# A graph network's attention stage rearranged, and its node rows loaded six to a partition

**Profile.** One profiled execution on the slowest core, in us unless ns is written; L12 is line 12 of the kernel. 1 busy time (PEld: TensorE's weight loads), 2 busy tenths in 40 slices (PEclk: granted clock), 3 DMA queues, 4 the chain that ended last, 5 costly groups with the idle time before them and its releaser, 6 DMA issues. The chain is left out here.

```text
span 1681.2 us, 26583 instructions
## 1 busy us (share of the span) xinstructions
PE 1419.0 (84%) x6450; PEld 1057.7 (63%) x6450; DVE 1448.8 (86%) x3479; ACT 922.4 (55%) x1963; POOL 610.8 (36%) x603
## 2 busy tenths in 40 slices
PE   4997899999788899999999999999999926646773
PEld 2443666666566677777777776666667726644552
DVE  3778799999988889999987799999988857778885
ACT  1222888888766667777733466666633315533330
POOL 6770777100000017760000057740000017766665
PEclk9756899999999999999999999999999965566555
DMA  7995566544311146765543388887743225322220
GB/s 186 305 292 174 155 182 179 156 140 141 109 53 57 59 132 199 205 194 163 173 151 120 116 246 252 253 242 215 219 146 125 85 63 148 90 55 78 83 70 22
DMA packets 206309, 253.67 MB, mean 151 GB/s; under 512 B 24523, under 2 KB 182215, under 8 KB 206221
## 3 DMA queue, kind: packets, MB, share of 16 engines
q1 hardware_dynamic: 177747, 214.16, 42.2%
q0 software_dynamic: 19008, 28.24, 6.8%
q10 hardware_dynamic: 9466, 10.27, 2.1%
HBM read 171.18 MB, written 82.38 MB: 151 GB/s over the span
## 5 line engine op out<-in xcount | busy, mean ns | idle before, releaser
L810 PE MATMUL gates<-w_h,h_t 97*128 97x288 f32 x2952 | 852.3, 414 | 32.2 <-DVE n L966 31.6
L810 PEld LDWEIGHTS gates<-w_h,h_t 97*128 97x128 f32 x2952 | 525.6, 191 | 171.3 <-DVE n L966 62.3
L876 ACT ACTIVATE rz<-gates 128x576 f32<-128x576 f32 x492 | 317.9, 646 | 353.5 <-PE gates L814 184.2
L183 POOL DMA_INDIRECT src_h<-h_table,src_row x198 | 203.5, 1028 | 608.6 <-DMA h_table<-n 548.9
L966 DVE TENSOR_TENSOR n<-gates,rz 128x288 f32<-128x288 f32 x492 | 247.1, 502 | 85.9 <-ACT rz L876 79.9
L824 ACT ACTIVATE h_t<-turn 96x384 f32<-96x384 f32 x492 | 234.6, 477 | 28.9 <-PE turn L779 28.6
L779 PE MATMUL turn<-ident,rows_a 128*96 128x128 f32 x1083 | 179.8, 274 | 32.4 <-issue 32.2
L642 POOL DMA_INDIRECT src_h<-out,src_row x99 | 94.2, 951 | 293.3 <-DMA out<-dst_h 253.8
L999 DVE TENSOR_TENSOR diff<-rz,diff 128x576 f32<-128x576 f32 (+1 forms) x249 | 196.9, 791 | 0.0
L814 PE MATMUL gates<-w_f,agg_t 97*128 97x288 f32 x594 | 196.5, 413 | 0.0
L779 PEld LDWEIGHTS turn<-ident,rows_a 128*96 128x96 f32 x1083 | 127.1, 127 | 105.0 <-issue 56.7
(11 more groups left out here) (168 smaller groups left out, 1626.7 us busy)
## 6 DMA issues: line engine op xcount, KB each, us to landing
h_table<-n SPq DMA_DIRECT2D x162, 288.0 KB, 2.5
rows_a<-h_table SPq DMA_DIRECT2D x162, 288.0 KB
x_rows<-in_x SPq DMA_DIRECT2D x65, 288.0 KB
rows_a<-in_x SPq DMA_DIRECT2D x65, 288.0 KB
rows_b<-in_x SPq DMA_DIRECT2D x65, 288.0 KB
out<-n SPq DMA_DIRECT2D x65, 288.0 KB, 3.6
run_marks<-goes_on SPq DMA_DIRECT2D x48, 288.0 KB, 3.7
att_goes_on<-goes_on SPq DMA_DIRECT2D x33, 156.0 KB
```

The costliest lines, as they stand in the source:

```text
L183: nc.gpsimd.indirect_dma_start(dest[:, t], None, table, bass.IndirectOffsetOnAxis(ap=idx[:, t:t + 1], axis=0)).then_inc(done, 16)
L810: last = nc.tensor.matmul(gates[par][:, j, 0:G3], h_t[par][:, P * j:P * (j + 1)], w_h[:], start=True, stop=True)
L876: nc.scalar.activation(rz[:, s.slot(k)], gates[(s.first + k) % 2][:, :, C:G3], ACTF.Sigmoid).then_inc(rz_ready, 1)
```

**Old kernel.**

- median of 3 runs: 1682.04 us (1681.73 to 1683.68)
- the profiled execution, its span: 1682.91 us, 1681.2 us
- busy: TensorE, VectorE, ScalarE, GpSimd: 1419.0, 1448.8, 922.4, 610.8 us
- VectorE's wait for x rows in the first stage: 33.2 us
- DMA queue that carries most: 177747 packets, 214.16 MB
- gathers of source rows for the attention, GpSimd: 99, 94.2 us busy
- scatters of the result, GpSimd: 99, 114.2 us busy

**Task.**

```python
h = relu(layernorm(x));  x = x + gru_rounds(h)          # three rounds, all nodes
h = relu(layernorm(x))
q, k, v = h @ Wq + bq, h @ Wk + bk, h @ Wv + bv          # 8 heads of 12
e = edge_attr @ We + be
score = exp(clip(sum(k[src] * q[dst] / sqrt(12) * e, per head), -5, 5))
out = segment_sum(v[src] * score, dst) / (segment_sum(score, dst) + 1e-6)
x = x + out
```

**Change tried.** The row order of a pair of dense units is new: a partition now takes six consecutive rows (2,304 bytes) where it took three rows of either unit (1,152 bytes each). In the attention the edge features are multiplied into the queries while these are made, so that the loop has one multiplication less; the moments are computed in two blocks for destinations (8 and 25 units) and two for sources (25 and 8); keys and values are projected by separate matmuls into banks of their own, and the sums that are turned back get a bank of their own; the addition of 1e-6 moves from VectorE to ScalarE; the loop is written out for all units, in a new order of operations.

```diff
-            return table[bass.ds(start, w * U), :].rearrange("(w p j) c -> p w (j c)", p=P, j=J)
+            return table[bass.ds(start, w * U), :].rearrange("(p w j) c -> p w (j c)", w=w, j=J)
...
-            projs = [st.enter_context(nc.psum_tensor(f"att_proj{k}", [P, J, 512], F32)) for k in range(2)]
-            turn = st.enter_context(nc.psum_tensor("att_turn", [P, 512], F32))
-            sums = st.enter_context(nc.psum_tensor("att_sums", [P, 512], F32))
+            keys, values = ([st.enter_context(nc.psum_tensor(f"att_{n}{k}", [P, 512], F32)) for k in range(2)] for n in ("keys", "values"))
+            turn, sums, back = (st.enter_context(nc.psum_tensor(f"att_{n}", [P, 512], F32)) for n in ("turn", "sums", "back"))
...
-            BACK_BLOCK = 8
-            BACK_ENDS = [min((b + 1) * BACK_BLOCK, EDGE_UNITS) for b in range(-(-EDGE_UNITS // BACK_BLOCK))]
+            BACK_STARTS, BACK_ENDS = (0, 8), (8, EDGE_UNITS)
+            SRC_STARTS, SRC_ENDS = (0, 25), (25, EDGE_UNITS)
...
                                      ).then_inc(back_loaded[n % NORM_RING], 16)
+                        sp.dma_start(e[n % NORM_RING][:], e_rows[v * P:(v + 1) * P, :]).then_inc(e_in[n % NORM_RING], 16)
...
-                    sp.wait_ge(scanned_back, n + 1)
+                    sp.wait_ge(query_made, n + 1)
...
+                def project(u, tiles=range(J)):
+                    if tiles[0] == 0:
...
                     for j in tiles:
-                        cols = slice(P * j, P * (j + 1))
-                        last = nc.tensor.matmul(proj[:, j, 0:2 * C], hs_t[par][:, cols], w_kv_sb[:], start=True, stop=True)
+                        rows = hs_t[u % 2][:, P * j:P * (j + 1)]
+                        nc.tensor.matmul(keys[u % 2][:, C * j:C * (j + 1)], rows, w_kv_sb[:, 0:C], start=True, stop=True)
+                        last = nc.tensor.matmul(values[u % 2][:, C * j:C * (j + 1)], rows, w_kv_sb[:, C:2 * C], start=True, stop=True)
...
+                for u in range(EDGE_UNITS):
+                    sum_edges(u)
+                    if u + 2 < EDGE_UNITS:
+                        project(u + 2, range(J - 1))
+                    turn_back(u)
+                    if u + 2 < EDGE_UNITS:
+                        project(u + 2, range(J - 1, J))
+                    if u + 3 < EDGE_UNITS:
+                        turn_sources(u + 3)
...
+                def z_of(u):
+
+                    act.wait_ge(back_done, u + 1)
+                    wait(act, mix_done, u - 1)
+                    nc.scalar.activation(z_inv[u % 2][:], by_tile(back, M_COLS)[:, :, C:M_COLS], ACTF.Identity, bias=small[:]).then_inc(z_added, 1)
+
+                for u in range(EDGE_UNITS):
                     act.wait_ge(clipped, u + 1)
                     wait(act, summed, u - 1)
-                    nc.scalar.activation(msg[k % 2][:, :, C:M_COLS], score[k % 2][:], ACTF.Exp).then_inc(weights_ready, 1)
-                    if exists(*later, EDGE_UNITS):
-                        sources_out(*later)
-
-                each_unit(act, EDGE_UNITS, body)
+                    nc.scalar.activation(msg[u % 2][:, :, C:M_COLS], score[u % 2][:], ACTF.Exp).then_inc(weights_ready, 1)
+                    if u:
+                        z_of(u - 1)
+                    if u + 3 < EDGE_UNITS:
+                        sources_out(u + 3)
+                    if u + NORM_RING < EDGE_UNITS:
+                        norm_sources(u + NORM_RING)
+                z_of(EDGE_UNITS - 1)
...
+                def key_by_query(u):
+                    dve.wait_ge(projected, u + 1)
+                    nc.vector.tensor_tensor(kq[u % 2][:], by_tile(keys[u % 2]), q_all[:, u * J:(u + 1) * J, :], ALU.mult).then_inc(kq_done, 1)
+
+                def scores(u):
+                    dve.wait_ge(kq_done, u + 1)
+                    wait(dve, weights_ready, u - 1)
+                    nc.vector.reduce_sum(score[u % 2][:], kq[u % 2][:].rearrange("p j (h d) -> p j h d", h=HEADS), axis=AXX
+                                         ).then_inc(score_summed, 1)
+                    dve.wait_ge(score_summed, u + 1)
+                    nc.vector.tensor_scalar(score[u % 2][:], score[u % 2][:], 5.0, -5.0, ALU.min, ALU.max).then_inc(clipped, 1)
+
+                def messages(u):
+                    dve.wait_ge(weights_ready, u + 1)
+                    wait(dve, summed, u - 1)
+                    weights = msg[u % 2][:, :, C:M_COLS].unsqueeze(3).to_broadcast([P, J, HEADS, HEAD_DIM])
+                    nc.vector.tensor_tensor(msg[u % 2][:, :, 0:C].rearrange("p j (h d) -> p j h d", h=HEADS),
+                                            by_tile(values[u % 2]).rearrange("p j (h d) -> p j h d", h=HEADS), weights, ALU.mult).then_inc(msg_ready, 1)
+
...
-                for n in range(BACK_BLOCK):
+                def query_with_edges(n):
+                    mine = q_all[:, BACK_ORDER[n] * J:(BACK_ORDER[n] + 1) * J, :]
+                    dve.wait_ge(q_copied, n + 1)
+                    dve.wait_ge(e_in[n % NORM_RING], 16 * (n // NORM_RING + 1))
+                    nc.vector.tensor_tensor(mine, e[n % NORM_RING][:].rearrange("p (j c) -> p j c", j=J), mine, ALU.mult).then_inc(query_made, 1)
+
+                for n in range(BACK_ENDS[0]):
                     destination_stats(n)
                 for n in range(EDGE_UNITS):
                     scan_back(n)
-                    if n + BACK_BLOCK < EDGE_UNITS:
-                        destination_stats(n + BACK_BLOCK)
-                for k in range(RING):
-                    source_stats(0, k)
-                dve.wait_ge(src_seen, RING)
+                    for later in range(BACK_ENDS[0] + 4 * n, min(BACK_ENDS[0] + 4 * n + 4, EDGE_UNITS)):
+                        destination_stats(later)
+                    if n >= 2:
+                        query_with_edges(n - 2)
+                for n in range(EDGE_UNITS - 2, EDGE_UNITS):
+                    query_with_edges(n)
+                for u in range(SRC_ENDS[0]):
+                    source_stats(u)
                 source_moments(0)
-                dve.wait_ge(q_copied, EDGE_UNITS)
...
+                dve.wait_ge(query_made, EDGE_UNITS)
+
+                key_by_query(0)
+                for u in range(EDGE_UNITS):
+                    scores(u)
+                    if u + 1 < EDGE_UNITS:
+                        key_by_query(u + 1)
+                    messages(u)
+                    if u:
+                        mix_up(u - 1)
+                    carry(u)
+                    for later in range(SRC_ENDS[0] + 2 * u, min(SRC_ENDS[0] + 2 * u + 2, EDGE_UNITS)):
+                        source_stats(later)
+                    if u == 6:
+                        source_moments(1)
+                mix_up(EDGE_UNITS - 1)
```

More of the change, by code:

```diff
@@ L1098, in build @@
             NORM_AHEAD = NORM_RING - 1
-            src_stats, src_moment = sb("att_src_stats", [P, RING * J, 6], stack=st), sb("att_src_moment", [P, 5, RING * J], stack=st)
+            src_stats, src_moment = sb("att_src_stats", [P, E_TILES, 6], stack=st), sb("att_src_moment", [P, 5, E_TILES], stack=st)
             dst_stats, dst_moment = sb("att_dst_stats", [P, E_TILES, 6], stack=st), sb("att_dst_moment", [P, 5, E_TILES], stack=st)
-            goes_on, e = ring("goes_on", [M_COLS, U]), ring("e", [P, J * C])
+            goes_on = ring("goes_on", [M_COLS, U])
+            e = [sb(f"att_e{k}", [P, J * C], stack=st) for k in range(NORM_RING)]
             goes_back = [sb(f"att_goes_back{k}", [C, U + 1], stack=st) for k in range(NORM_RING)]
@@ L1105, in build @@
             no_later = sb("att_no_later", [C, 1], stack=st)
+            small = sb("att_small", [P, 1], stack=st)
             hs, hd = ([sb(f"att_{n}{k}", [P, J, C], stack=st) for k in range(NORM_RING)] for n in ("hs", "hd"))
@@ L1115, in build, with by_tile @@
+            def by_tile(bank, cols=C):
+                return bank[:, 0:J * cols].rearrange("p (j c) -> p j c", j=J)
             in_loaded = [sem(f"att_in_loaded{k}", st) for k in range(RING)]
             back_loaded = [sem(f"att_back_loaded{k}", st) for k in range(NORM_RING)]
+            e_in = [sem(f"att_e_in{k}", st) for k in range(NORM_RING)]
             BACK_ORDER = list(range(EDGE_UNITS - 1, -1, -1))
-            BACK_BLOCK = 8
-            BACK_ENDS = [min((b + 1) * BACK_BLOCK, EDGE_UNITS) for b in range(-(-EDGE_UNITS // BACK_BLOCK))]
+            BACK_STARTS, BACK_ENDS = (0, 8), (8, EDGE_UNITS)
@@ L1123, in build @@
                      "summed", "carried", "back_done", "z_added", "z_inverted", "mix_done", "mixed", "ones_ready")
-            (dst_seen, src_seen, back_step, moment_step, d_normed, d_turned, scanned_back, q_projected, q_copied,
-             s_normed, s_turned, s_t_ready, projected, kq_done, kqe_done, score_summed, clipped, weights_ready, msg_ready,
+            (dst_seen, src_seen, back_step, moment_step, d_normed, d_turned, scanned_back, q_projected, q_copied, query_made,
```

(164 more changed lines are left out.)

18 lines of the change are left out of this document (3 added, 15 removed).

**After the run.** The kernel now needs 3.8% more time.

The changed kernel takes 1747.28 us (median of 4 runs, 1745.73 to 1748.48) against 1682.28 us for the kernel before: ratio 1.0385, 95% interval 1.0367 to 1.0403, 65 us slower. The profiled execution has a span of 1745.7 us.

What follows compares the result with a forecast made beforehand. Full DMA engines were taken to bound the first stage, and GpSimd's scatters to end the kernel: 1682 - 8 (x rows) - 25 (scatters ending earlier) = 1649 us, 8 times in 10 between 1634 and 1666.

Steps and rivals of the forecast that it cites:

- The pace of the loop: Attention loop: TensorE's chain through the scan about 4.2 us per unit, VectorE's own work 3.9, the scatters' 4.15.
- The start of the loop: Attention: the loop cannot start sooner than now, about 1486, since the first moment block wants 75 of 99 gathers.
- Keys and values apart: Attention loop: splitting keys and values costs TensorE about 0.5 us per unit, 2 x 43.3 us instead of 69.2.
- Twice the size of the pieces: First stage, x rows: doubled pieces raise 298 GB/s to 360, 64 us to 53; 8 of the 11 us counted.
- The pauses for moments: Attention scatters on GpSimd: three pauses of 6.13 us, every eight units while VectorE computes moments, go away.
- The way to the other side: Attention: half-clock TensorE needs 5.5 us per unit, pieces of x gain nothing, about 1686 us; chance of slower 0.04.

**Why the prediction was wrong.**

The forecast was 1649 us, 33 us faster; the kernel became 65 us slower. The main cause is one line in ScalarE's order. The new loop copies the turned sources of unit u + 3 between the exponentials of units u and u + 1, and the transposes it waits for are the last that TensorE does for unit u. So each exponential waits for the whole of TensorE's work on the unit before, a copy of 0.47 us and a normalising of 1.18 us, and TensorE's next block waits for the exponential: a ring of one unit, which takes 6.84 us. With that copy alone put one unit earlier the kernel took 1686.82 us instead of 1747.28, and a unit 4.81 us. A second loss, of about 18 us, lies ahead of the loop, in loads that were asked for too late; with both repaired the kernel took 1670.41 us.

1. **The pace of the loop, forecast 4.2 us per unit.** This step failed. The forecast took the longest chain through TensorE and VectorE's scan, and the sums of work per engine; that ScalarE works its queue in order was in neither. ScalarE has about 2 us of work per unit and was the least busy engine of the loop (47.9 of 180 us from 1520 to 1700); what counted was what stood ahead of the exponential. Over 33 units the loop took 224.2 us, where 33 x 4.15 = 137 had been counted for the scatters that follow its pace. That ScalarE keeps its order is seen here: scores clipped at 1562.57 had their exponential at 1566.04, right behind the normalising. The Trainium skill, Perfetto Trace Analysis, section Tensor Engine Instruction (MATMUL, LD_WEIGHTS), says the same in a remark: the execution queues of ScalarE, VectorE and GpSimd are strictly first in, first out. The trace agrees. Even without the ring 4.2 was too low: with the copy one unit earlier a unit took 4.81 us, TensorE being busy for 144 of the 155.5 us between the first and the last product of keys and queries, at a granted clock of 0.50.

2. **The start of the loop, forecast about 1486.** It was 1504.4. The forecast asked only when 75 gathers have landed. The query stage ahead of it became 11.3 us longer instead of shorter: the load of a later row of marks used to be asked for after a scan, and now had to wait for the multiplication of edge features that comes two units after that scan; VectorE's scans waited 22.6 us for marks. With the loads of marks and edge features apart the kernel took 1729.45 us, 18 less, and the loop started at 1486.7, held by a gather as forecast. TensorE's granted clock in the query stage was higher there (0.69 against 0.50), so a part of the 18 us may be the clock's. The 75 statistics in one go cost VectorE 12 us on the way to the loop when they were not hidden behind the gathers.

3. **Keys and values apart, priced at 0.5 us per unit.** By TensorE's busy time, which the forecast reckoned with, the price was 0.81 us per unit (95.9 us instead of 69.2 over 33 units, at a granted clock of 0.50 in the loop instead of 0.59). By the time of a unit it came out near: with both other losses repaired, one matmul for both took the kernel from 1670.41 to 1655.40 us, and a unit from 4.86 to 4.42 us. That this agrees with 0.5 may be in part luck, since the granted clock of the two loops differed (0.50 and 0.65). In the changed kernel itself the ring set the pace, and this price can't be seen in it.

4. **Twice the size of the pieces, forecast 8 us.** The direction holds and the size was half: the change of the row order alone, in the kernel before, gave 1679.74 us, ratio 0.9977 (0.9961 to 0.9994), about 4 us. Two steps failed. The rate of the full DMA engines in the first stage did not go from 298 to the 360 GB/s taken from an edge stage with a DMA share of 0.16: six traces with the new row order show 298 to 312 there. The edge stage itself gives 359 to 375 in every trace, so it isn't a matter of rounding; why its rate doesn't carry over to full engines stays open. And less waiting was counted as time: in the changed kernel VectorE's wait for x rows did fall from 33.2 to 22.4 us, about as hoped, but its wait for TensorE in the ranking of the edges rose from 5.0 to 14.4, and all before the attention became only 2.5 us shorter. The Trainium skill, DMA: Bandwidth & Descriptors, section Specifications, puts the smallest transfer that runs at line rate at 512 bytes. Both sizes of piece, 1,152 and 2,304 bytes, are above that, and the 0 to 5% seen here agree with it more than the 20% that were forecast.

5. **The pauses for moments, forecast to go.** They went: between the first and the last scatter no idle time of GpSimd is longer than 3.31 us, where three were 6.13. The 25 us that this was to bring were within reach, though not with two matmuls for keys and values: with the ring opened, the loads apart and a single matmul the kernel takes 1655.40 us, and from the first to the last scatter it is 135 us (1504.01 to 1639.07), where 137 had been forecast.

6. **The way to the other side.** A slower kernel was named, at about 1686 us, with TensorE at half clock needing 5.5 us per unit. TensorE was at half clock (0.50 throughout the loop), but only two thirds busy (119.64 of 180 us from 1520 to 1700), so it wasn't what set 6.84 us; and at the same clock a unit took 4.81 us with the copy one unit earlier, not 5.5.

Not tried: smaller first blocks of sources, and the product of keys and queries behind the messages.

**What to carry to other kernels.**

When the order of a software pipeline is changed, go round each engine's queue and ask what the instruction ahead waits for; an engine with little work can hold a loop if a wait that belongs to the end of a unit stands ahead of work that the start of the next one needs. A load that shares its trigger with another load gets the later of the two triggers. A matmul split in two to get banks apart has a price that shows once TensorE is the busiest engine of the loop: here 15 us of 1670. And a wait that shrinks is not yet time: ask which wait comes next on the same engine.

**What was not expected of the hardware.**

TensorE's granted clock was not higher where TensorE was busier. In the loop with both repairs it was 0.50 (1.2 GHz) over 100 us with TensorE 92% busy, and 0.62 on average with 83% busy when keys and values came from one matmul. In the query stage, two kernels with the same instructions there had clocks of 1.00 and 0.50 between 1432 and 1452 us: the first has the loads of marks and edge features apart, the second the copy on ScalarE one unit earlier besides. The columns are the window, its length, the busy us of TensorE, its weight loads, VectorE, ScalarE and GpSimd, then the clock, the DMA share and GB/s.

```profile
1432.00:1452.00 20.00, 18.24 (x134) 14.45 (x133) 19.18 (x31) 20.00 (x60) 15.12 (x17) 1.00 1.01 250
```

```profile
1432.00:1452.00 20.00, 20.00 (x98) 19.79 (x97) 14.53 (x22) 15.98 (x44) 15.12 (x17) 0.50 0.72 200
```

From the first statistics of destinations to those of sources the stage took 75.0 us in the one (1383.61 to 1458.61, mean clock 0.69) and 83.1 in the other (1383.93 to 1467.02, mean clock 0.54). Each is one profiled execution; what decides the clock there stays open, and some us of each experiment's time may hang on it. Nor does a busy share say which came first: at a lower clock the same matmuls last longer (the 198 for the queries kept TensorE busy for 43.3 us at a mean clock of 0.57 and 51.9 us at 0.50).
